# Regrouped sums, moved row groups and idle transposes in a field-pair interaction kernel

## What was changed

- The units that each engine sums are written out as strings (D, A, P for DVE, ACT, POOL) where a weighting function chose them before. Tile 1: units 13 and 16 (12 pairs) go from ACT to DVE. Tile 2: unit 33 (12 pairs) goes from POOL to DVE. Tile 3: units 5 and 20 (28 pairs) go from POOL to ACT. Tile 0 is as before.
- POOL gathers 12 fields of tile 3 ahead of its folds in tile 2, where there were 11.
- In tile 0, PE transposes the first two row groups of tile 1 at units 33 and 36, where it was 27 and 34. In later tiles one group goes from unit 16 to 17 and one from 34 to 35.
- The tail parts are cut and placed anew; from tile 1 on ACT copies a bank three units ahead in its own order, where it was two.
- PE transposes the identity into a t_ps bank that is about to be used ("fill"): 24, 8 and 3 times ahead of the first three row groups, twice behind each row group at units 0 to 11, once per unit from 14 to 38 of tile 0, and 6, 2 and 3 times in the tail of the last tile. For this, PE in tile 0 waits for the bank ahead of its jobs and not behind them.

```diff
+SUMMED_BY = ("DADADADDADADAADAADADADADADADADADADADADA",
+             "DADADADDADADADDADDADADADADADADAPAPDPAPA",
+             "DADADADDAPADADPADPADAPADAPADAPADADDPAPA",
+             "DADADADPAPAPADPADPADAPAPAPAPAPAPAPDPADD")
+POOL_UNITS = tuple(tuple(u for u in range(UNITS) if by[u] == "P") for by in SUMMED_BY)
+ACT_UNITS = [{u for u in range(UNITS) if by[u] == "A"} for by in SUMMED_BY]
...
-EARLY_GATHERS, GATHERS_EACH = (32, 32, 11, 0), (0, 0, 3, 0)
+EARLY_GATHERS, GATHERS_EACH = (32, 32, 12, 0), (0, 0, 3, 0)
...
-ROWS_AT = {5: 2, 16: 3, 27: 0, 34: 1}
+FIRST_ROWS_AT, ROWS_AT = {33: 0, 36: 1}, {5: 2, 17: 3, 27: 0, 35: 1}
...
-TAIL_PARTS = {9: (0, 0, 4), 11: (1, 0, 2), 12: (1, 2, 4), 13: (1, 4, 6), 14: (1, 6, 8),
-              18: (2, 0, 2), 19: (2, 2, 3), 20: (2, 3, 5), 21: (2, 5, 6), 22: (2, 6, 8), 23: (2, 8, 9), 24: (2, 9, 11),
-              25: (2, 11, 12), 29: (3, 0, 2), 30: (3, 2, 4), 31: (3, 4, 6), 32: (3, 6, 8), 36: (4, 0, 2)}
+TAIL_PARTS = {9: (0, 0, 4), 12: (1, 0, 3), 13: (1, 3, 6), 14: (1, 6, 8),
+              19: (2, 0, 2), 20: (2, 2, 4), 21: (2, 4, 6), 22: (2, 6, 8), 23: (2, 8, 10), 24: (2, 10, 12),
+              30: (3, 0, 2), 31: (3, 2, 4), 32: (3, 4, 6), 33: (3, 6, 8), 37: (4, 0, 2)}
...
-JOB_LAG = 2
+FIRST_JOB_LAG, JOB_LAG = 2, 3
...
-    after = [at for at in range(TOTAL) if max(at - JOB_LAG, 0) == g]
+    after = [at for at in range(TOTAL) if max(at - (JOB_LAG if at >= UNITS else FIRST_JOB_LAG), 0) == g]
...
+FILL_GROUPS, FILL_COPIES, FILL_UNITS = {0: 24, 1: 8, 2: 3}, range(0, 12), range(14, UNITS)
...
+            def fill(bank, times):
+                for _ in range(times):
+                    pe.transpose(bank[:, ROWS:2 * ROWS], ident[:, :], ident[:, :])
+
             for g in range(TOTAL):
                 tile, u = divmod(g, UNITS)
                 m, i0, n, extra = UNITS_OF[u]
+                if g >= T_BUFFERS and tile == 0:
+                    pe.wait_ge(product_ready, g + 1 - T_BUFFERS)
+                bank = t_ps[g % T_BUFFERS][:, 0, :]
                 for kind, *job in jobs_at(g):
                     if kind == "rows":
+                        if tile == 0 and job[0] == 0:
+                            fill(bank, FILL_GROUPS.get(job[1], 0))
                         transpose_rows(*job)
+                        if g in FILL_COPIES:
+                            fill(bank, 2)
                     else:
                         tail(*job)
 
+                if g in FILL_UNITS:
+                    fill(bank, 1)
                 pe.wait_ge(job_done, rows_job(tile, m))
-                if g >= T_BUFFERS:
+                if g >= T_BUFFERS and tile > 0:
                     pe.wait_ge(product_ready, g + 1 - T_BUFFERS)
...
             for o in range(H1 // 128):
                 pe.matmul(h1_ps[o], w1c_sb[:, o * 128:(o + 1) * 128], ctx_sb[:, TILES * ROWS:(TILES + 1) * ROWS],
                           start=True, stop=False)
+            fill(job_ps, 6)
 
             pe.wait_ge(dve_summed, through(DVE_ORDER, TOTAL - 1))
             pe.wait_ge(act_copied, 2 * TILES)
             transpose_pij(TILES - 1, EARLY_BLOCKS).then_inc(last_mm, 1)
+            fill(act_ps, 2)
             pe.wait_ge(last_act, 2)
             add_z(EARLY_BLOCKS).then_inc(last_mm, 1)
+            fill(act_ps, 3)
```

More of the change, by code:

```diff
@@ L59, in first_unit @@
     return next(u for u, unit in enumerate(UNITS_OF) if unit[0] == m)
-POOL_UNITS = ((), (31, 33, 35, 37), (9, 14, 17, 21, 25, 29, 33, 35, 37), (5, 7, 9, 11, 14, 17, 20, 21, 23, 25, 27, 29, 31, 33, 35))
+SUMMED_BY = ("DADADADDADADAADAADADADADADADADADADADADA",
+             "DADADADDADADADDADDADADADADADADAPAPDPAPA",
+             "DADADADDAPADADPADPADAPADAPADAPADADDPAPA",
+             "DADADADPAPAPADPADPADAPAPAPAPAPAPAPDPADD")
+assert all(len(by) == UNITS for by in SUMMED_BY)
+POOL_UNITS = tuple(tuple(u for u in range(UNITS) if by[u] == "P") for by in SUMMED_BY)
+ACT_UNITS = [{u for u in range(UNITS) if by[u] == "A"} for by in SUMMED_BY]
+assert all(later <= earlier for earlier, later in zip(ACT_UNITS, ACT_UNITS[1:]))
 POOL_LEVELS = (32, 16, 8)
 POOL_LAG = 5
-EARLY_GATHERS, GATHERS_EACH = (32, 32, 11, 0), (0, 0, 3, 0)
+EARLY_GATHERS, GATHERS_EACH = (32, 32, 12, 0), (0, 0, 3, 0)
 assert sum(a + b * len(c) for a, b, c in zip(EARLY_GATHERS, GATHERS_EACH, POOL_UNITS)) >= (TILES - 1) * FIELDS
@@ L74, in pooled @@
     return g >= 0 and g % UNITS in POOL_UNITS[g // UNITS]
[L79 to L105, removed]
 def by_act(g):
@@ L210, in jobs_at @@
                 found.append(("rows", 0, group))
-    group = ROWS_AT.get(u)
+    group = (ROWS_AT if tile else FIRST_ROWS_AT).get(u)
     if group is not None:
```

## The program it belongs to

```python
e = jnp.stack([tbl_0[ids[:, 0]], ..., tbl_31[ids[:, 31]]], axis=1)     # 512 x 32 x 64
p, q = e[:, rows, :], e[:, cols, :]                                    # 496 pairs
pij = jnp.einsum('bpe,dpe,bpd->bp', p, kernel, q)
z = pij @ W.T + b                                                      # 256
h = jnp.concatenate([z, dense_ctx], axis=1)
h = jnp.maximum(h @ W_top1 + b_top1, 0.0)                              # 512
h = jnp.maximum(h @ W_top2 + b_top2, 0.0)                              # 256
y = h @ W_top3
```

## The kernel as it stood

| | us | share of the span |
|---|---|---|
| time of the profiled execution | 254.95 | |
| its span | 253.1 | 100% |
| PE busy | 202.8 | 80% |
| DVE busy | 206.2 | 81% |
| ACT busy | 205.7 | 81% |
| POOL busy | 186.2 | 74% |
| POOL in the chain that ended last | | 30% |
| ACT in that chain | | 26% |
| PE in that chain | | 25% |
| "issue" in that chain | | 10% |

### Profiler output for the unedited kernel

The page is one execution under the profiler, slowest core; times in us unless marked ns, Lnnn a source line. Parts: engine busy times, 40 slices in busy tenths (PEclk is TensorE's granted clock), DMA queues, the critical chain, the costliest instruction groups (busy, mean ns, idle before and its releaser), DMA issues.

```text
span 253.1 us, 4955 instructions
## 1 busy us (share of the span) xinstructions
PE 202.8 (80%) x952; PEld 99.0 (39%) x952; DVE 206.2 (81%) x250; ACT 205.7 (81%) x1826; POOL 186.2 (74%) x218
## 2 busy tenths in 40 slices
PE   0377877649768798979988699969864999999866
PEld 0223332223223354444433264435332454454555
DVE  0036999976999999997999889988966979998931
ACT  2026899994999999998989999998798598599921
POOL 5777777777777777777887788888886866899500
PEclk9999999976999999988999999999995899999968
DMA  4467999422221111111001200000100000000000
GB/s 104 127 174 214 323 367 319 101 42 48 43 44 27 31 27 28 26 30 26 16 3 21 30 16 16 17 18 18 19 18 8 1 0 1 3 1 0 0 3 0
DMA packets 10271, 14.61 MB, mean 58 GB/s; under 512 B 4209, under 2 KB 5601, under 8 KB 10242
## 3 DMA queue, kind: packets, MB, share of 16 engines
q1 hardware_dynamic: 6146, 10.10, 12.8%
q0 software_dynamic: 4096, 4.20, 8.4%
HBM read 14.28 MB, written 0.00 MB: 56 GB/s over the span
## 4 chain that ended last, share of the span: by engine, by line
POOL 30%; ACT 26%; PE 25%; issue 10%; DVE 6%; DMA 2%; DVEq 0%
POOL emb L399 23%; ACT product L630 22%; PE t_ps L501 15%; POOL product L411 7%; DVE product L589 4%; PE job_ps L472 2%; ACT product L633 2%; PE t_ps L543 1%; PE job_ps L455 1%; PE job_ps L436 1%; DVE pij L576 1%; DMA emb<-tbl,ids_sb 1%; PE job_ps L462 1%; ACT emb_t L619 1%; DMA ids_sb<-ids 1%
## 5 line engine op out<-in xcount | busy, mean ns | idle before, releaser
L630 ACT ACTIVATE product<-product 128x64 f32<-128x64 f32 x812 | 176.0, 450 | 10.6 <-DVE product L589 10.4
L589 DVE TENSOR_TENSOR product<-t_ps,emb 128x1024 f32<-128x1024 f32 (+4 forms) x156 | 154.5, 1022 | 31.4 <-PE t_ps L501 17.3
L630 ACT ACTIVATION_READ_ACCUMULATOR product<-product 128x1 f32 x812 | 168.8, 365 | 0.0
L501 PE MATMUL t_ps<-k_sb,emb_t 64*128 64x512 f32 (+5 forms) x624 | 149.9, 581 | 21.5 <-DVE product L589 17.8
L399 POOL DMA_INDIRECT emb<-tbl,ids_sb x128 | 121.4, 948 | 38.8 <-issue 36.0
L501 PEld LDWEIGHTS t_ps<-k_sb,emb_t 64*128 64x128 f32 x624 | 55.1, 198 | 70.7 <-issue 54.3
L411 POOL TENSOR_TENSOR product<-product 128x256 f32<-128x256 f32 (+5 forms) x84 | 64.1, 769 | 11.9 <-DVE product L589 7.1
L576 DVE TENSOR_REDUCE pij<-product 128x16 f32<-128x128 f32 (+5 forms) x86 | 61.5, 723 | 5.5 <-POOL product L411 5.5
L619 ACT COPY emb_t<-job_ps 128x128 f32<-128x128 f32 (+1 forms) x28 | 15.5, 554 | 20.4 <-PE job_ps L436 20.3
L436 PE MATMUL job_ps<-ident,emb 128*128 128x128 f32 x64 | 15.0, 330 | 18.0 <-DMA emb<-tbl,ids_sb 15.5
L633 ACT ACTIVATE product<-product 128x64 f32<-128x64 f32 x60 | 26.3, 443 | 2.6 <-DVE product L589 2.5
(11 more groups left out here) (42 smaller groups left out, 50.7 us busy)
## 6 DMA issues: line engine op xcount, KB each, us to landing
emb<-tbl,ids_sb POOLq DMA_INDIRECT x128, 2.5
k_sb<-k_cols SPq DMA_DIRECT2D x2, 496.0 KB, 5.5
k_sb<-k_cols SPq DMA_DIRECT2D x2, 464.0 KB, 5.2
k_sb<-k_cols SPq DMA_DIRECT2D x2, 432.0 KB, 3.6
k_sb<-k_cols SPq DMA_DIRECT2D x2, 400.0 KB, 4.6
k_sb<-k_cols SPq DMA_DIRECT2D x2, 368.0 KB, 4.6
k_sb<-k_cols SPq DMA_DIRECT2D x2, 336.0 KB, 3.2
k_sb<-k_cols SPq DMA_DIRECT2D x1, 608.0 KB, 5.3
```

The costliest lines, as they stand in the source:

```text
L501: done = pe.matmul(t_ps[g % T_BUFFERS][:, half, 0:width], rows[own, m, :], k_sb[own, at:at + width], start=True, stop=True)
L589: done = dve.tensor_tensor(product[g % PRODUCT_BUFFERS][:, 0:2 * width].rearrange("p (h x) -> p h x", h=2), t_ps[g % T_BUFFERS][:, :, 0:wi ...
L630: done = act.activation(terms, terms, ACT.Copy, accum_out=act_ps[:, at:at + 1])
```

## Expected

No single engine was taken to bound the kernel (PE, DVE, ACT each about 80% busy), but stalls between them. Gains of 3, 3, 1 and 0.5 us summed to 7.5 us, so 247.5 us, range 243.5 to 252.5 us.

## On the chip

The kernel now needs 1.0% less time.

The changed kernel is faster by 1.0%: 252.62 us (median of 6 runs) against 254.83 us, ratio of the compared runs 0.9896, 95% interval 0.9855 to 0.9937. In a second set, with ten more runs, it took 252.77 us against 254.64 us, ratio 0.9896 (0.9854 to 0.9937). The compared executions of the second set spread from 250.3 to 253.8 us. The profile shown here as "after" is that of an execution of 250.3 us, one of the fastest; there is none of an execution near the median.

The account below looks back on a forecast made before the run.

Parts of the forecast that it names:

- The stall at 52 us: Tile 0: PE stands 3.0 us for tile 1's gathers, DVE then 3.7 us; moving the group six units later wins 3 us.
- The fold near 190 us: DVE waits 4.1 us for a POOL fold; without unit 33 it comes about 6 us earlier, 3 us counted.
- The last layers: Matmuls at the end run at a lower clock, about 2.8 us to win; idle transposes might hold it, 1 us counted.
- The moved sums: Sums moved between engines and the earlier copies about balance: 0.5 us more gain.
- The way to the other side: Tile 0's last 25 units: idle transposes, some 8 us, delay PE, and ACT's 28 more pairs move stalls: 257 us; slower 0.08.

## Review

### Why the prediction was wrong: a lead that POOL's queue took back

The forecast was 247.5 us (243.5 to 252.5); measured were 252.6 us, just past the upper end, and by the ratio of 0.9896 about a third of the 7.5 us came. The main cause is that gains were added up that lie in front of one and the same queue: POOL (GpSimd) runs nearly without a break from its first gather at 2.7 us to its fold of tile 2's unit 37, and time that the other engines win ahead of that fold is spent waiting for it. That fold ended 3.2 us earlier than in the kernel before (191.2 us against 194.4 us), and 3.3 us is the lead that DVE (VectorE) had behind it, where 6 us had been added up for the two stalls ahead of it.

- **The stall at 52 us (3 us counted: PE, TensorE, stood 3.0 us for gathers that had not landed, and DVE 3.7 us behind it).** Right in place and size, wrong as a gain. Moving the two row groups to units 33 and 36 of tile 0 put DVE 3.9 us further ahead within six units. With that part of the change alone in the kernel before, DVE was 3.5 us ahead at unit 30 of tile 0 and 0.8 us at unit 4 of tile 3, its waits for POOL's folds in tile 2 had grown from 5.5 to 9.2 us, and the kernel took 0.9973 (0.9952 to 0.9993) of the time before, 0.7 us of 254.6 us. The step that failed is "as DVE and ACT are full on both sides, I count 3 us". Full engines next to a stall say that it is worth its length there, not that it is at the end. The trace before could have told: POOL's gathers begin every 1.25 us and it waited for other engines for only 0.8 us before its fold of unit 35 ended at 191.8 us, so a lead ahead of that fold could not move it.
- **The fold near 190 us (3 us counted: DVE waited 4.1 us for POOL's fold of unit 35).** Right for that fold and too large for the queue: it ended at 186.2 us, 5.6 us earlier (about 6 us forecast), and the 4.1 us are gone. But two of the gathers that ran ahead of it before run behind it now, so the next fold, that of unit 37, came only 3.2 us earlier, and DVE stood 0.9 us for it. Of these 3.2 us, 2.1 us are the fold of unit 33 that POOL no longer has; about 0.4 us came from an earlier 96th gather and 0.5 us from a wait of POOL for DVE at 130 us that is gone. This is the whole gain ahead of the queue's end, that of the stall at 52 us with it. It fits three traces: DVE's lead at unit 4 of tile 3 and how much earlier POOL's fold of unit 37 ended were 3.3 and 3.2 us in the changed kernel, 2.6 and 2.6 us with six and not twelve gathers ahead of the first fold of tile 2 and four and not three behind each, and 0.8 and 0.9 us with the row groups alone moved in the kernel before. No run had the shorter queue without the moved row groups, so what it is worth alone is not shown.
- **The last layers (1 us counted).** The working was wrong in size: at the rate of the 12 matmuls the 4 and the 16 would be 2.3 us shorter, not 2.8 us. In the execution of 250.3 us these 20 matmuls took 2.7 us and not 5.0 us (0.71 + 2.02 against 1.22 + 3.75), and from the last product to the end it took 13.0 us instead of 14.8 us. In the trace with the idle transposes of tile 0 alone the clock was low there and it took 16.1 us. So the term is 1.9 us where it is won, and cannot be counted on in every execution; what part the idle transposes next to these matmuls have in it, the runs do not settle.
- **The moved sums (0.5 us counted, as a gain with the earlier copies).** Right in sign ahead of POOL's folds: in the changed kernel DVE won 1.2 us between units 0 and 36 of tile 1 and 1.6 us between units 10 and 12 of tile 2, which it did not with the row groups alone moved. What in the change did it was not taken apart, and POOL's queue took it back with the rest. In tile 3, behind that queue, the lead shrank by 1.0 us between units 21 and 24, and 0.8 us of that came back by unit 36. That ACT (ScalarE), with 28 pairs more, is the cause is not shown: it was busy for 14.97 of the 15 us from 220 to 235 us, but so it was in the kernel before.
- **The way to the other side (257 us, by idle transposes on PE's path in tile 0).** It did not happen: in two traces with them DVE was 0.3 and 0.4 us behind the kernel before at unit 24 of tile 0, no more than in the kernel with the row groups alone moved, which has none (0.4 us). They are not a side matter, though: without all of them the kernel took 255.02 us, 0.9997 (0.9952 to 1.0042) of the time before, and with them 0.9896 (0.9854 to 0.9937). The forecast gave them 1 us, all in the last layers; with those of the last layers alone it was 0.9954 (0.9913 to 0.9994), with those of tile 0 alone 0.9933 (0.9897 to 0.9969).

So the execution of 250.3 us is 3.3 us ahead behind POOL's queue, loses 0.5 us to unit 36 of tile 3 and wins 1.9 us in the last layers, 4.6 us of the 7.5 us. The median is 2.4 us above it. No trace shows where an execution near the median loses them; those had a lower mean granted clock.

One way to lose more than the lead is in the trace without any idle transposes, of an execution of 256.98 us. Being 5.0 us early, DVE stood 3.7 us in front of the first fold of tile 2, PE stood 3.8 us behind DVE, and then PE's clock was at half rate from 152 to 169 us (granted clock 0.60 and 0.55 in the two stretches of 10 us from 150 us), with PE full and DVE busy for less than half of the second. The lead of 5.0 us became a lag of 6.9 us. The same stand is in the trace with the idle transposes of tile 0 alone, with 10.2 us at half rate. The Trainium skill, on the page "TensorE: Matmul & The Clock Gate", section "HAM oscillation — how this bites in real kernels", describes the same: waits for data between groups of matmuls let PE's clock fall back to half rate; these traces agree, with a wait of 3.8 us for another engine in the place of one for data. The idle transposes of tile 0 do not remove the stand. In the profiled execution of the changed kernel DVE's wait was only 1.8 us and the clock stayed up, but it had come late by chance: PE had stood 3.4 us at 25 us for something that the trace does not name. Nor did the clock fall there with six gathers ahead of the fold or with the row groups alone moved, where that wait was gone or 0.15 us. The length of one wait does not decide it alone, though: in the changed kernel the clock fell at 194 us, where PE's longest wait was 1.9 us.

What stays open: by what way the idle transposes bring the 1% that is gone without them, and how it divides between tile 0 and the last layers; and whether an execution of the changed kernel near the median has the long stand at 150 us. With six gathers ahead of the first fold there is no such stand, but the kernel was not faster over its runs (0.9918, 0.9883 to 0.9953): in its trace POOL's fold of unit 37 ended 0.6 us later than in the changed kernel, and the clock fell three times between 167 and 198 us.

### What to carry to other kernels

Before adding up stalls, find the engine whose queue runs without a gap past all of them. Here all gains ahead of that queue's last item together were worth 3.3 us, and the queue had become 3.2 us shorter. POOL was at 74% busy, the least of the four, and still set the pace: the gaps between its gathers (0.30 us each, 36 us in all) don't count as busy and delay the next gather all the same. Test a gain alone and look for the wait that grows by the same amount; and read the lead behind the last item that can hold it, not one item earlier, where it was still 4.3 us here.

### What the runs showed of the hardware that was not expected

- An indirect gather took POOL 0.95 us and 0.30 us to the next one, 1.25 us each, in all six traces that are compared here: the 96th gather began at 121.4 to 121.9 us in each. The Trainium skill's "GPSIMD Engine Reference", section "Key points", gives POOL as the only engine for gathers; no run here tried another one.
- Executions of one and the same kernel differ by how much of the time PE's clock is up. Of the changed kernel, those at 250.1 to 250.4 us had a mean granted clock of 0.966 to 0.986, those at 252.3 to 253.8 us 0.945 to 0.959.
- A delay ahead of POOL's queue was paid back. In the profiled execution of the changed kernel DVE was 3.0 us behind at unit 24 of tile 0, where two other traces with the same idle transposes were 0.3 and 0.4 us behind; its wait for the first fold of tile 2 was shorter by 1.9 us than that with the idle transposes of tile 0 alone (1.8 and 3.7 us), and behind that fold the leads were the same within 0.2 us (1.8 and 1.9 us).
- In the kernel before, PE began at the lower clock, which its row of granted clocks does not show: the windows before 20 us say 1.00, but four matmuls took 1.01 us that took 0.60 us behind the idle transposes. That did not bring DVE ahead: at unit 24 of tile 0 it was 0.3 us ahead of the kernel before without them, and 0.3 and 0.4 us behind it in two traces with them. The two lines, before and after:

```profile
10.67 1.01 PE L501 MATMUL t_ps<-k_sb,emb_t 64*128 64x192 f32 x4 [0.35 <-ACT emb_t L619]
```

```profile
10.65 0.60 PE L493 MATMUL t_ps<-k_sb,emb_t 64*128 64x192 f32 x4
```
